# Four node stages of a graph network: loops over pairs of 256 nodes against straight-line code in units of 512 nodes

## The diff under test

The four node stages are written out in full, without loops. A unit is 512 nodes (13 units, the last of 256; 1024 nodes in the last stage, 7 units), and 50 tiles of 128 nodes are computed in place of 52. Each engine works on another unit at a time: in stage 2, for example, VectorE starts unit k while TensorE does the first linear layer of unit k-1, the second of k-2, the third of k-3 and the tables of k-5. Most buffers are rings of two or three units.

In stages 2 and 3 the sums of weights are picked out per node and head (a 4-column matmul per tile), and 200 columns are inverted in two calls. Stage 1 picks the sum of weights, the sum and the sum of squares per node with three one-column matmuls per tile, and computes the variance for 8 to 16 tiles at a time; the linear layer then reads `acc` itself, and the scales are applied to its output. Layer norm's last step moves from VectorE to ScalarE (scale and shift per row). Stage 3 folds the batch norm into the matmuls and replaces the exponential's argument by one that needs no minimum.

The padded copy of x in DRAM shrinks to its last 256 rows, the loads of x for a stage are issued somewhat earlier, and every hardware loop that stays carries `hint_back_edge=True`.

The stages of TensorE (1, 2), two parts of ScalarE, and stages 1 and 3 of VectorE:

```diff
-GN = 256
-GK = GN // P
-NP_ = 26 * GN
-GROUPS = NP_ // GN
-GPAIRS = GROUPS // 2
+NP_ = 52 * P
+NR = 50 * P
+UN = 512
+UNITS = 13
+TILES = 50
+PER_UNIT = [4] * 12 + [2]
+SUPERS = 7
+PER_SUPER = [8] * 6 + [2]
+NORM_BATCHES = ((0, 2), (2, 5), (5, 9), (9, 13))
...
+        def rounds(engine, start, end):
+            return nc.Fori(start, end, engines=bass.OrderedEngineSet([engine.engine]), hint_back_edge=True)
         def skewed_chunks(engine, edges):
             edges(True, False, True)(0, 0, 0)
             both = edges(True, True, True)
-            with engine.Fori(0, PAIRS - 1) as i:
+            with rounds(engine, 0, PAIRS - 1) as i:
                 both(2 * i + 1, i, 1)
                 both(2 * i + 2, i + 1, 0)
...
+            def turn(src_ap, ps, n, sems, done):
+                for k in range(n):
+                    ins = nc.tensor.transpose(ps[:, k * P:k * P + P], src_ap[:, k * P:k * P + P], ident[:, :])
+                ins.then_inc(sems[done], 1)
...
+            def nodes1():
+                def sums(u):
+                    pe.wait_ge(n1["num_squared"], u + 1)
+                    first_of = [lo for lo, _ in NORM_BATCHES]
+                    if u in first_of[1:]:
+                        pe.wait_ge(n1["sums_read"], first_of.index(u))
+                    for k in range(PER_UNIT[u]):
+                        at, i = UN * u + k * P, 3 * (4 * u + k)
+                        mm(bank[6][:, i:i + 1], acc[:, 1, at:at + P], ident[:, 0:1], start=True, stop=True)
+                        mm(bank[6][:, i + 1:i + 2], acc[:, 0, at:at + P], one_c, start=True, stop=True)
+                        ins = mm(bank[6][:, i + 2:i + 3], sq1(u)[:, k * P:k * P + P], one_c, start=True, stop=True)
+                    ins.then_inc(n1["sums_done"], 1)
+                def turn_x(u):
+                    pe.wait_ge(n1[f"x_in{u % 3}"], 16 * (u // 3) + 16)
+                    if u >= 2:
+                        pe.wait_ge(n1["xt_copied"], u - 1)
+                    turn(x1(u), bank[7 * (u % 2)], PER_UNIT[u], n1, "x_turned")
+                def scores(u):
+                    pe.wait_ge(n1["xt_copied"], u + 1)
+                    if u:
+                        pe.wait_ge(n1["zx_scaled"], u)
+                        pe.wait_ge(n1["zn_read"], u)
+                    for k in range(PER_UNIT[u]):
+                        at = UN * u + k * P
+                        mm(bank[1][:, k * P:k * P + P], xt1(u)[:, k * P:k * P + P], w_n[:, 0, 0:D], start=True, stop=True)
+                        ins = mm(bank[2][:, k * P:k * P + P], acc[:, 0, at:at + P], w_n[:, 1, 0:D], start=True, stop=True)
+                    ins.then_inc(n1["z_done"], 1)
+                sums(0)
+                sums(1)
+                turn_x(0)
+                for u in range(UNITS + 3):
+                    if u + 1 < UNITS:
+                        turn_x(u + 1)
+                    if u < UNITS:
+                        scores(u)
+                    for k in (2 * u + 1, 2 * u + 2) if u else (2,):
+                        if 2 <= k < UNITS:
+                            sums(k)
+                    if u >= 3:
+                        tables(n1, bank[4:6], newt1(u - 3), 0, u - 3)
+                    if 0 <= u - 2 < UNITS:
+                        if u >= 3:
+                            pe.wait_ge(n1["newt_copied"], u - 2)
+                        turn_new(n1, new1(u - 2), bank[3], u - 2)
...
+            def pick_dens(phase, sems, lo, hi):
+                for i in range(lo, hi):
+                    ins = mm(den_ps[phase][:, H * i:H * i + H], acc[:, 1, P * i:P * i + P], sel[:, :], start=True, stop=True)
+                ins.then_inc(sems["dens_done"], 1)
+            def nodes2():
+                halves = [0]
+                def next_half(n):
+                    i = halves[0]
+                    halves[0] += 1
+                    if i >= 3:
+                        pe.wait_ge(n2["h_biased"], i - 2)
+                    return bank[2 + i % 3][:, 0:n]
+                def turn_num(u):
+                    if u:
+                        pe.wait_ge(n2["num_read"], u)
+                    turn(acc[:, 0, UN * u:UN * u + UN], bank[0], PER_UNIT[u], n2, "num_turned")
+                pick_dens(2, n2, 0, 8)
+                turn_num(0)
+                for k in range(UNITS + 5):
+                    u = k - 1
+                    if 0 <= u < UNITS:
+                        pe.wait_ge(n2["mid_ready"], u + 1)
+                        if u >= 4:
+                            pe.wait_ge(n2["newt_copied"], u - 3)
+                        turn(mid2(u), bank[1], PER_UNIT[u], n2, "mid_turned")
+                    u = k - 2
+                    if 0 <= u < UNITS:
+                        n = P * PER_UNIT[u]
+                        pe.wait_ge(n2["h1_ready"], u + 1)
+                        for o in range(2):
+                            z = next_half(n)
+                            mm(z, w2[:, 0, o * P:o * P + P], ha2(u)[:, 0:n], start=True, stop=False)
+                            mm(z, w2[:, 1, o * P:o * P + P], ha2(u)[:, 512:512 + n], start=False, stop=True).then_inc(n2["h_done"], 1)
+                    u = k - 5
+                    if u >= 0:
+                        tables(n2, bank[6:8], newt2(u), 1, u)
+                    u = k - 1
+                    if 0 <= u < UNITS:
+                        n = P * PER_UNIT[u]
+                        pe.wait_ge(n2["midt_copied"], u + 1)
+                        for o in range(2):
+                            z = next_half(n)
+                            mm(z, w1[:, 0, o * P:o * P + P], midt2(u)[:, 0:n], start=True, stop=False)
+                            mm(z, w1[:, 1, o * P:o * P + P], acc[:, 1, UN * u:UN * u + n], start=False, stop=True
+                               ).then_inc(n2["h_done"], 1)
+                    u = k - 3
+                    if 0 <= u < UNITS:
+                        pe.wait_ge(n2["h2_ready"], u + 1)
+                        if u:
+                            pe.wait_ge(n2["h3_read"], u)
+                        for j in range(PER_UNIT[u]):
+                            z = bank[5][:, j * P:j * P + P]
+                            mm(z, hb2(u)[:, j * P:j * P + P], w3[:, 0, :], start=True, stop=False)
+                            ins = mm(z, hb2(u)[:, 512 + j * P:512 + j * P + P], w3[:, 1, :], start=False, stop=True)
+                        ins.then_inc(n2["h3_done"], 1)
+                    if k + 1 < UNITS:
+                        turn_num(k + 1)
+                    if k == 0:
+                        pe.wait_ge(n2["dens_read"], 1)
+                        pick_dens(2, n2, 8, TILES)
+                    u = k - 4
+                    if 0 <= u < UNITS:
+                        if u + 3 < UNITS:
+                            pe.wait_ge(n2["midt_copied"], u + 4)
+                        turn_new(n2, new2(u), bank[1], u)
+            def nodes3():
+                def turn_x(u):
+                    pe.wait_ge(n3[f"x_in{u % 3}"], 16 * (u // 3) + 16)
+                    if u:
+                        pe.wait_ge(n3["xt_copied"], 2 * u)
+                    for k in range(PER_SUPER[u]):
+                        ins = nc.tensor.transpose(bank[4 + k // 4][:, k % 4 * P:k % 4 * P + P], x3(u)[:, k * P:k * P + P], ident[:, :])
+                    ins.then_inc(n3["x_turned"], 1)
+                def scaled_nums(u):
+                    if u:
+                        pe.wait_ge(n3["num_read"], u)
+                    for k in range(PER_SUPER[u]):
+                        at = 2 * UN * u + P * k
+                        ins = mm(bank[k // 4][:, k % 4 * P:k % 4 * P + P], acc[:, 0, at:at + P], diag3, start=True, stop=True)
+                    ins.then_inc(n3["num_done"], 1)
+                mm(bank[7][:, 0:P], bn_scale.to_broadcast([P, P]), ident[:, :], start=True, stop=True).then_inc(n3["row_done"], 1)
+                pick_dens(3, n3, 0, 8)
+                turn_x(0)
+                pe.wait_ge(n3["weights_ready"], 2)
+                scaled_nums(0)
+                for u in range(SUPERS):
+                    pe.wait_ge(n3["xt_copied"], 2 * u + (PER_SUPER[u] + 3) // 4)
+                    if u:
+                        pe.wait_ge(n3["arg_ready"], u)
+                    for k in range(PER_SUPER[u]):
+                        z = zb[:, k // 4, k % 4 * P:k % 4 * P + P]
+                        mm(z, xt3(u)[:, k * P:k * P + P], w_res[:, :], start=True, stop=False)
+                        ins = mm(z, shift_one.to_broadcast([P, P]), ident[:, :], start=False, stop=True)
+                    ins.then_inc(n3["res_done"], 1)
+                    if u == 0:
+                        pe.wait_ge(n3["dens_read"], 1)
+                        pick_dens(3, n3, 8, TILES)
+                    if u + 1 < SUPERS:
+                        turn_x(u + 1)
+                        scaled_nums(u + 1)
...
+            def normalise(sems, wanted, done, into, y, ln, u, n):
+                act.wait_ge(sems[wanted], u + 1)
```

(164 more changed lines are left out.)

813 lines of the change are left out of this document (404 added, 409 removed).

## The program it belongs to

```python
# layer 0: normalise 256 columns, linear, leaky, residual, layer norm
h = concatenate([nfeat, attn_feat], axis=1)      # attn_feat = weighted sum / sum of weights
x = _layernorm(x + _leaky_relu(_inst_norm(h) @ W_n.T + b_n))
# layer 1: x = _layernorm(x + num / den)          # den per node and head, 4 heads of 32 columns
# layer 2: three linear layers on [x, agg, u]
h = leaky_relu(concatenate([x, agg, u[batch]]) @ w1 + b1)
x = _layernorm(x + leaky_relu(h @ w2 + b2) @ w3 + b3)
# layer 3: residual linear, batch norm with given statistics, elu
o = num / den + x @ W_res + bias
x = _layernorm(x + elu((o - bn_mean) * rsqrt(bn_var + BN_EPS) * bn_gamma + bn_beta))
```

## Where the time went without the edit

| what | us |
|---|---|
| median of three runs | 4973.39 (4968.86 to 4980.11) |
| profiled execution: own time / span | 4977.21 / 4975.4 |
| nodes 0, PE busy from about 75 to 160 | 85 |
| nodes 1, from about 1740 to the first gather at about 2108 | 368 |
| nodes 2, from about 3240 to the first gather at about 3658 | 418 |
| nodes 3, from about 4780 to the end | 195 |
| edges 0 / 1 / 2, the stretches between | about 1570 / 1130 / 1120 |
| busy: PE / DVE / ACT / POOL | 3232.4 / 3321.4 / 1911.5 / 2544.8 |

### One profiled run, no edit

The page is one execution under the profiler, slowest core; times in us unless marked ns, Lnnn a source line. Parts: engine busy times, 40 slices in busy tenths (PEclk is TensorE's granted clock), DMA queues, the critical chain, the costliest instruction groups (busy, mean ns, idle before and its releaser), DMA issues.

```text
span 4975.4 us, 103965 instructions
## 1 busy us (share of the span) xinstructions
PE 3232.4 (65%) x22923; PEld 2999.5 (60%) x22923; DVE 3321.4 (67%) x11037; ACT 1911.5 (38%) x6292; POOL 2544.8 (51%) x2594
## 2 busy tenths in 40 slices
PE   4677777877777644366666666655556666666642
PEld 2577777777777633356666666644446666666631
DVE  4387888888778844446666666655546666666677
ACT  1455555555555311133434333311123333333322
POOL 1575555555555000177777777500057777777710
PEclk6699999999999855567777777777767777777765
DMA  4554444454444111143333333200122222222211
GB/s 109 151 143 122 124 129 120 123 134 128 127 127 128 44 28 32 28 83 79 79 77 78 78 77 79 57 22 26 26 43 54 54 54 54 54 53 54 54 29 34
DMA packets 776653, 384.92 MB, mean 77 GB/s; under 512 B 430072, under 2 KB 722912, under 8 KB 776218
## 3 DMA queue, kind: packets, MB, share of 16 engines
q1 hardware_dynamic: 696410, 213.62, 18.6%
q0 software_dynamic: 79872, 168.00, 13.7%
HBM read 356.64 MB, written 27.80 MB: 77 GB/s over the span
## 4 chain that ended last, share of the span: by engine, by line
PE 26%; DVE 19%; POOL 19%; issue 16%; ACT 6%; DMA 5%; DVEq 3%; SPq 1%; ACTq 0%; POOLq 0%
POOL gall L565 19%; PE bank L928 5%; PE bank L929 4%; DVE dots L1434 3%; DMA gall<-x_pad 2%; PE zb L905 2%; ACT ze L658 2%; PE zb L963 2%; DVE ze L1425 2%; PE zb L964 2%; PE zb L965 2%; DVE s_oh L1453 2%; DVE acc L1466 2%; DMA gall<-src_tab,idx 1%; PE bank L887 1%
## 5 line engine op out<-in xcount | busy, mean ns | idle before, releaser
L565 POOL DMA_INDIRECT gall<-src_tab,idx x2496 | 2472.4, 991 | 801.1 <-issue 730.0
L928 PE MATMUL bank<-s_oh,gall 128*128 128x128 f32 x3328 | 748.0, 310 | 192.7 <-ACT ze L722 191.4
L1382 DVE TENSOR_TENSOR acc<-acc,bank 128x256 f32 x1664 | 700.9, 421 | 31.7 <-PE bank L929 14.7
L929 PE MATMUL bank<-s_oh,ze 128*128 128x128 f32 x3328 | 704.3, 297 | 0.0
L928 PEld LDWEIGHTS bank<-s_oh,gall 128*128 128x128 f32 x3328 | 568.0, 214 | 215.7 <-issue 193.3
L1350 DVE TENSOR_SCALAR s_oh<-iota_row,rel 128x128 f32<-128x128 f32 x1664 | 489.5, 297 | 273.9 <-PE bank L929 210.2
L929 PEld LDWEIGHTS bank<-s_oh,ze 128*128 128x128 f32 x3328 | 567.3, 214 | 0.0
L625 ACT ACTIVATE oht<-bank 128x512 f32<-128x512 f32 x416 | 247.7, 595 | 776.6 <-PE zb L905 590.9
L572 POOL MEMSET acc<- 128x13312 f32 x3 | 33.6, 11192 | 931.7 <-PE bank L1052 454.6
L974 PE MATMUL bank<-s_oh,ze 128*128 128x128 f32 x1664 | 346.3, 291 | 205.9 <-DVE acc L1466 165.2
L887 PE MATMUL bank<-ident,s_oh 128*128 128x128 f32 x1664 | 449.9, 286 | 11.3 <-DVE s_oh L1350 9.0
(11 more groups left out here) (253 smaller groups left out, 6116.8 us busy)
## 6 DMA issues: line engine op xcount, KB each, us to landing
win<-dst_tab SPq DMA_DIRECT2D x832, 65.0 KB
efr<-in_edge_attr_dram SPq DMA_DIRECT2D x104, 384.0 KB
gall<-src_tab,idx POOLq DMA_INDIRECT x2496
s_oh<-rel_d SPq DMA_DIRECT2D x104, 256.0 KB, 3.8
win<-dst_tab SPq DMA_DIRECT2D x1664, 2.0 KB
efr<-in_edge_attr_dram SPq DMA_DIRECT2D x104, 192.0 KB
gall<-x_pad SPq DMA_DIRECT2D x104, 128.0 KB, 2.3
efr<-in_edge_attr_dram SPq DMA_DIRECT2D x103, 128.0 KB
```

Of the source, the lines that this page charges most:

```text
L565: pool.indirect_dma_start(g(q, j, width), None, src_tab[k], bass.IndirectOffsetOnAxis(idx[:, q, j:j + 1], 0)).then_inc(gather_in[q][j // S ...
L928: mm(slot[:, 0:P], vals(j), s_oh[:, j, :], start=True, stop=True)
L929: mm(slot[:, P:2 * P], dens(j), s_oh[:, j, :], start=True, stop=True).then_inc(agg_done, 1)
L1382: v.tensor_tensor(win_acc, win_acc, agg_ps(j % AGG_RING).rearrange("p (a n) -> p a n", a=2), ALU.add).then_inc(acc_done, 1)
```

## On the chip

Change in run time: -10.6%.

The kernel after takes 4443.35 us (median of 4 runs, 4436.72 to 4448.93) against 4976.75 us of the kernel before beside it: a ratio of 0.8937, 95% interval 0.8917 to 0.8957. The span of the profiled execution fell from 4975.4 to 4447.1 us, by 528.3 us.

| stage | before, us | after, us | difference | forecast |
|---|---|---|---|---|
| nodes 0 | 90.4 | 53.1 | -37.3 | -20 |
| edges 0 | 1574.1 | 1545.1 | -29.0 | -30 |
| nodes 1 | 367.7 | 160.1 | -207.6 | -203 |
| edges 1 | 1130.8 | 1134.7 | +3.9 | 0 |
| nodes 2 | 418.5 | 248.8 | -169.7 | -178 |

A forecast was written before the change was run, and what follows sets the result against it. The prediction took the node stages as bound by latency, not by an engine, and edges 1 and 2 as paced by GpSimd's gather issue. Its terms summed to minus 526, 4447 us; it said 4450 us, between 4360 and 4560.

The forecast's parts named there:

- the skew of units: Node stages: units skewed so rounds overlap; each stage should fall to its busiest engine's load plus filling and draining.
- The forecast of 240 us: Nodes 2: 418 to 240 us, minus 178; TensorE 307 us at 438 ns, half at full clock, VectorE 145.
- the inversion: Nodes 1, 2 and 3: inverting all sums, about 40 us in each, nearly disappears.
- 203 us: Nodes 1: 368 to 165 us with filling, minus 203; TensorE 155 us at clock 0.50, VectorE 90.
- The forecast of 100 us: Nodes 3: 195 to 100 us, minus 95; four matmuls per tile make 88 us on TensorE, VectorE about 60.
- the mis-sized term: Nodes 0: already 83% TensorE at half clock; fewer tiles and gaps take 85 to 65 us, minus 20.
- The loops: Edges 0: VectorE's loop jump costs 3.4 us a round; the hint hides about 30 us over 12 rounds.
- The rival that would have made it slower: Written-out code: fetching it costs some 11.5 us over 46 units, 530 us come back, 4980 us; chance of slower 0.01.

## Afterwards

### Why the prediction was right, and which of its reasons were not

The forecast was 4450 us for 4973; measured were 4443.35 against 4976.75, a ratio of 0.8937 (0.8917 to 0.8957). Between the traces the four node stages fell by 508.4 of 528.3 us (37.3, 207.6, 169.7 and 93.8), while TensorE's and ScalarE's busy times stayed within 2.3% of those before. The main cause is overlap: the work on one unit of nodes, and its load of x, no longer wait for the end of the unit before. With this taken out of the kernel after (each engine finishes a unit before it begins the next, and x is loaded one unit at a time), its span was 4767.1 us for 4447.1: 320 of 528.3 us came back, in stages 1, 2 and 3 (80, 182 and 63 us; stage 2 then took 431.0 us, more than the 418.5 before). But "overlap" is not one thing, and the forecast took it for one.

1. *Stage 2: the skew of units, as argued.* The forecast said that TensorE waits for the normalised rows of its own round. With the instructions of the kernel after and each engine finishing a unit before it begins the next, the stage took 428.5 us, against 248.8 with the skew and 418.5 before. The forecast of 240 us, from TensorE between half and full clock (307 and 154 us) and VectorE at 145, was 9 us off; TensorE was busy 142.28 of 180 us at a granted clock of 0.86. The skew is not the only way to a part of this gain: in the kernel before VectorE waited 39.8 us for x in this stage, and issuing both loads of a round ahead of its stores took 41 of the 418.5 us off without any skew.

2. *Stage 1: the right size for a reason that was half missed.* The forecast had nothing but the skew, beside the inversion, to explain 203 us. Without the skew the stage takes 225.3 us, against 160.1 with it: 65 of 208 us. A larger part was an order of DMA: in the kernel before, the load of the second group's x stood behind the first group's stores in SyncE's queue, and these waited for the tables of the round. With both loads issued first, and nothing else changed in the kernel before, the whole kernel took 4852.3 us for 4994.4 (0.9700, 0.9652 to 0.9747), and stage 1 took 285.7 us for 367.7. TensorE's wait for x, 80.9 us in the trace of before, could have been read there; the forecast looked at the wait for VectorE beside it. These shares overlap and are not to be added: the skew also hides what a bad order costs. The 60 us between 285.7 and 225.3 were not taken apart. Loading x further ahead is a part of it (without that, and without the skew, the stage took 240.4 us); the inversion, which in the kernel before had 25 to 31 us of the path here, variances for many tiles at once and wider operations are candidates.

3. *What bounds stage 1 now: named, but only its first half, and the 160 us are in part luck.* The forecast had TensorE at half clock throughout, 155 us, with filling 165. It took 160.1. In 70 us of its first half TensorE was busy all the time at a granted clock of 0.63; in the 60 us behind them the clock was 0.80 and TensorE busy for 34.39. Over the whole stage it worked 126.65 us, not 155, and the waits were longer than the 10 us given to filling. With one small matmul per tile instead of three the stage took 140.2.

4. *Stage 3: the skew did nothing.* Without it the stage took 98.9 us, with it 99.2. What counted was loading x ahead and letting TensorE transpose and multiply it ahead: with x loaded only after the unit before, and no skew, it took 161.8 us, 70.0 us of them waits of TensorE for x. The forecast of 100 us was met with both of its terms too high: it had TensorE at 88 us and VectorE at about 60, for which it gave no row, and they worked 68.87 and 49.85 of 99 us, at a granted clock of 0.71. The waits made up the rest. That leaves 31 us to 193.0 that no run takes apart; larger and fewer operations are a candidate.

5. *The inversion: mostly off the path.* The forecast said that about 40 us of inversions in each of three stages nearly disappear, and not how much of them anything had waited for. They did vanish from VectorE (40.4 us became 1.6 in stage 2). But with 4 of 256 columns inverted in the kernel before, the kernel went from 4993.3 to 4944.3, 49 us less for some 120 us of inversions; stages 1 and 2 had it all and stage 3 nothing. There the inversion of the next round ran while x was on its way. The forecast's sum was not harmed, since it went from stage time to stage time and did not add the inversion.

6. *Nodes 0: the mis-sized term.* 20 us were forecast, 37.3 measured. The forecast kept the clock of 0.50. In the new form the clock was 1.00 and the DMA engines full at 218 GB/s, against 132 before. What raised the clock is open: six result banks in place of two are not it (52.3 us with two, at 1.00). Nor is it the order of loads and stores alone: with the loads first, in the old form, the stage stayed at 89.9 us and at 0.50. Larger units and loads three units ahead were not tried.

7. *The loops: right in place, nearly in size.* 30 us were forecast in edges 0 and none in edges 1 and 2, which GpSimd's gathers pace. The hint alone, in the kernel before, gave 25 us (0.9951, 0.9934 to 0.9967), all in edges 0 (1553.5 us against 1579.0 without it on the same chip). That VectorE's idle spans once a round, which the forecast took for the cost of the loop's jump, are the whole of the cost is not shown: the hint alone left 19.4 of 37.6 us of them, and kernels without any took no less time in edges 0. Edges 1 and 2 did not quite keep their time: in all four kernels with the new node stages they took 1132.0 to 1137.8 and 1127.2 to 1132.4 us, in all four with the old ones 1130.8 to 1131.5 and 1122.7 to 1125.2. These few us are open.

The rival that would have made it slower, code fetched anew at 11.5 us per unit, did not come: in nodes 1, 2 and 3 none of VectorE's longest waits is one for its own issue.

### What to carry to other kernels

Sum a stage by the load of its busiest engine at the clock that the rows show, plus filling; that forecast held here to 9 us per stage for stages 1 to 3, even where the reason for the waits was misread, and in stages 1 and 3 with luck: the engine worked 19 to 28 us less there than forecast and waited longer. Before a stage is rewritten, look at every wait of the engine that starts its chain, the ones for DMA first, and at the order in which one queue issues loads and stores that wait: issuing both loads of a round ahead of its stores gave 142 of 4994 us, by itself. Taking out an expensive operation gains its time only if the engine has nothing to wait for around it; of some 120 us of inversions, about 50 were on the path.

### What the runs showed of the hardware

A TensorE that was busy all the time was not at full clock here. The weight loads at the start of nodes 1 of the kernel after (timeline: start, us, engine, line; two loads each), with one-column matmuls back to back behind the edge stage:

```profile
1676.30 0.30 PEld L1194 LDWEIGHTS bank<-cols,gall 128*128 128x128 f32 x2
1676.52 0.42 PEld L1192 LDWEIGHTS bank<-ident,acc 128*128 128x128 f32 x2
1676.82 0.55 PEld L1193 LDWEIGHTS bank<-cols,acc 128*128 128x128 f32 x2
```

Two loads go from 0.30 to 0.55 us. Two windows of 10 us, one in nodes 1 (28 of 48 matmuls with one column) and one in nodes 2 (all 48 with four columns), show the engine full at 1.2 GHz:

```profile
1700.00:1710.00 10.00, 10.00 (x48) 10.00 (x49) 6.29 (x29) 3.01 (x8) 0.00 (x0) 0.50 0.09 28
2980.00:2990.00 10.00, 10.00 (x48) 10.00 (x49) 0.00 (x0) 0.00 (x0) 0.00 (x0) 0.50 0.00 1
```

The Trainium skill says in "TensorE: Matmul & The Clock Gate", Part 1, that "the default state is throttled, and activity releases the throttle". The lower level is that of these rows, but here the engine was busy 10.00 of 10 us and stayed at 0.50, and the measurement decides. In nodes 0 of the same kernel, with matmuls of 128 and 260 columns, it was busy 7.14 of 10 us at 1.00.

Once a round of edges 0 VectorE stood idle for up to 3.9 us (37.6 us in 11 spans); with the hint on the loops alone it was up to 2.3 us (19.4 us in 9 spans), and in the kernel after, which has the hint too, no such span is among VectorE's waits. The Trainium skill gives about 51 ns for a branch that is always taken and about 108 ns for a compare and branch in "Advanced Engine Details and Errata", Control Flow Timing. The spans measured here, 3.4 us on average, are over 30 times the longer of the two, so the branch itself is not what they show.

A store that waits holds what stands behind it in an engine's queue: SyncE issued the load of the second group 6.9 us after that of the first, with the first group's stores between them; with the loads ahead of the stores, it issued both within 1.12 us.
